# Attention with a routed expert layer on one core: the token-placing counts moved by a step, and the experts every 6 steps instead of every 7

## The chip, the core and the metric

The kernel runs on one core of a Trainium2 chip. Times are device microseconds of one execution. The engines named here are PE (TensorE, matrix products), DVE (VectorE), ACT (ScalarE), POOL (GpSimd, which here issues the indirect DMAs) and SP (SyncE, which issues the other DMAs). Each engine executes its own instruction list in order; semaphores order work between engines.

## The reference

The input x is 8 sequences of 256 tokens of 128 features. The output is x + attention(norm(x)) + experts(norm(x)).

```python
x = L0_attn_x
xn = _layernorm(x, axis=-1)
# attention: 16 heads of width 8, causal, softmax, output projection
h = xn @ W1 + b1 ; q, k, v = split(h)
w = softmax(tril(q @ k.T / sqrt(8)))
attn = (w @ v) @ Wp + bp
# experts: each of 8 experts takes its 512 best-scoring tokens of 2048
scores = softmax(xt @ wg, axis=-1)
top_scores, sel = top_k(scores.T, 512)
routed = xt[sel] * top_scores
h = silu(routed @ w1) * (routed @ w3)
out = zeros_like(xt).at[sel].add(h @ w2)
return x + attn + out
```

## The kernel before, in words

After a start in which x is normalized and turned, the kernel is one loop of 96 **steps**: 8 sequences (n) of 12 steps (s). Step g is 12n + s. In a step PE makes one *nat* unit (scores with queries on the partitions, `nat_unit`, lines 1205 to 1212, of a sequence 11 steps ahead, so the last nat unit stands in step 84) and one *tr* unit (scores with keys on the partitions, `tr_unit`, lines 1228 to 1235). DVE reduces the nat unit to row maxima (`max_unit`, line 887), ACT takes the exponential of the tr unit (`exp_unit`, line 683), and in steps 1, 4, 7 and 10 PE multiplies with v (`pv`, line 1256). Through one more bank, `misc_ps`, go the smaller jobs, each in a fixed step s: q and k projection of a later sequence in 0, transposed maxima in 2 and 8, transposed outputs in 4 and 11, the projection of the output in 9, v in 10. nat and tr have two banks each, so PE may be two units ahead of DVE or ACT.

For the experts the 512th largest score of each expert is found bit by bit (one bit a step up to step 19). Then come DVE's chains that turn this limit into positions: `mark_tokens` (lines 933 to 939) in step MARK, `rank_tokens` (942 to 951) in step RANK, `place_rows` and `spread_rows` (954 to 968) in steps PLACE and SPREAD, `take_meta` (970 to 978) in step SLOT_META. Between them PE sums over partitions with tiny products: `count_marked` (lines 1162 and 1163) waits for the first chain and releases the second, `count_taken` (1167 and 1169) waits for the second and releases the third, `slot_rows` (1175) waits for the third and releases `take_meta`. POOL makes `rank_e` (line 562) from the second chain's result.

Every expert e then has stages at fixed steps, counted from FIRST_EXPERT + SPACING * e by the table of offsets:

```python
FIND, SCALE, TURN, GATE_UP, GATED, DOWN, SCATTER = -2, 5, 6, (7, 9), (8, 10), 11, 12

def expert_at(n, s, stage):
    e, r = divmod(STEPS * n + s - FIRST_EXPERT - stage, SPACING)
    return e if r == 0 and 0 <= e < NE else None
```

- FIND: PE `slot_ranks` (line 1189) into `ff_ps[1]`, the bank named `up_ps`; DVE `find_tokens` (lines 983 to 989), which comes early in DVE's step. PE waits for `hid_up` of the expert two before, since that expert's `up` product used the same bank.
- offsets 0 to 3: POOL `gather` (line 540), four indirect DMAs.
- SCALE: DVE `scale_rows` (line 998). TURN: PE `turn_rows` (line 1282) into `ff_ps[1]`, after `scaled_up`; ACT `take_rows` (line 654).
- GATE_UP: PE `gate_up` for each half of the hidden width (lines 1296 and 1298), gate into `ff_ps[0]`, up into `ff_ps[1]`; ACT `tanh` (line 697). GATED: DVE `gated` (lines 1023 and 1027), the first thing in DVE's step.
- DOWN: PE `down` (line 1305) into `ff_ps[0]`; ACT `take_y` (line 662); SP loads the weights of expert e + 2 into the freed slot.
- SCATTER and the three steps after it: POOL `scatter` (line 552), four indirect DMAs that add into an array in device memory. The first waits for `y_free` and for all four of the expert before.

With 25 + 7e the stages fall on these remainders of a period of 7 steps: FIND and SCALE (of the expert before) share a step, TURN is in the next step, then gate and up, a step between, gate and up, a step between, down. POOL issues in step order, gathers ahead of scatters within a tile number.

At the end, SP waits for the last scatter, loads the sums (line 442), DVE adds them to the attention result (lines 1017 and 1073) and SP stores the output (line 445).

Of the kernel before, what the change touches and what calls it, by code (L numbers as in the profile page):

```python
# [18 lines left out]
def attention_moe_block(nc, x, w_qk, b_qk, w_v, b_v, w_p, b_p, w_gate, w1, w3, w2, out):  # L19
# [27 lines left out]
    with ExitStack() as ctx:  # L47
# [228 lines left out]
        STEPS = 12  # L276
# [5 lines left out]
        BIT_STEPS = (1,) * 20  # L282
        assert LEAD_BITS + sum(BIT_STEPS) == BITS

        MARK, RANK, PLACE, SPREAD, SLOT_META = 20, 21, 22, 22, 23
        FIRST_EXPERT = 25
        SPACING = 7

        FIND, SCALE, TURN, GATE_UP, GATED, DOWN, SCATTER = -2, 5, 6, (7, 9), (8, 10), 11, 12

# [1 line left out]
# [4 lines that stand above are left out]
# [6 lines left out]
        def nat_at(n, s):  # L302

            u = STEPS * n + s + LEAD
            return divmod(u, STEPS) if u < STEPS * B else None
# [4 lines left out]
        def bits_at(n, s):  # L310
            g = STEPS * n + s
            done = LEAD_BITS + sum(BIT_STEPS[:g])
            return range(done, done + sum(BIT_STEPS[g:g + 1]))
# [136 lines left out]
        def _(pool):  # L450
# [105 lines left out]

            for n in range(B):
                for s in range(STEPS):
                    if STEPS * n + s == RANK:

                        pool.wait_ge(taken_up, 1)
                        pool.tensor_tensor(rank_e[:], rank[:].unsqueeze(1).broadcast_to([P, NE, P]),  # L562
                                           sel_exp[:].unsqueeze(2).broadcast_to([P, NE, P]),
                                           ALU.mult).then_inc(rank_e_up, 1)
                    for tile in range(SLOT_TILES):
                        if expert_at(n, s, tile) is not None:
                            gather(expert_at(n, s, tile), tile)
                        if expert_at(n, s, SCATTER + tile) is not None:
                            scatter(expert_at(n, s, SCATTER + tile), tile)
# [508 lines left out]
        def _(pe):  # L1078
# [283 lines left out]
            for n in range(B):  # L1362
                for s in range(STEPS):
                    if nat_at(n, s):
                        nat_unit(*nat_at(n, s))
                    tr_unit(n, s)
                    for k in bits_at(n, s)[:1]:
                        count_bit(k)
                    for key in misc_uses(n, s):
                        fill_misc(key)  # L1370
                    if s == 1 and n > 0:
                        pv(n - 1, 3)
                    if s in (4, 7, 10):
                        pv(n, s // 3 - 1)
                    for k in bits_at(n, s)[1:]:
                        count_bit(k)
                    if expert_at(n, s, FIND) is not None:
                        slot_ranks(expert_at(n, s, FIND))
                    if expert_at(n, s, TURN) is not None:
                        turn_rows(expert_at(n, s, TURN))  # L1380
                    if expert_at(n, s, DOWN) is not None:
                        down(expert_at(n, s, DOWN))
                    for c in range(HC):
                        if expert_at(n, s, GATE_UP[c]) is not None:
                            gate_up(expert_at(n, s, GATE_UP[c]), c)
                    g = STEPS * n + s
                    if g == MARK:
                        count_marked()
                    if g == RANK:
                        count_taken()  # L1390
                    if g == SPREAD:
                        slot_rows()
            pv(B - 1, 3)
            for key in LAST_USES:
# [36 lines left out]
```

## Time and profile before

| | value |
|---|---|
| three runs | 253.48, 256.28, 261.11 us (median 256.28) |
| the profiled execution | 253.16 us, of which the span from first to last instruction is 251.4 us |
| PE busy | 196.0 us, 78% of the span |
| DVE busy | 162.0 us, 64% |
| ACT busy | 123.6 us, 49% |
| POOL busy | 101.7 us, 40% |
| chain that ended last | PE 44%, DVE 28%, ACT 8%, issue 7%, POOL 5%, DMA 4% |
| mean granted TensorE clock | 0.87 of full speed |

Busy time of PE is modelled for pipelined products and overlaps from one to the next; what ends a wait says more than a share. The chain of waits goes back from the last instruction to what released it. A row of the timeline has the start, the duration, engine, line, operation, output and inputs, the count, and in brackets the idle time of the engine before it with what ended it.

### The profile page before, as it was taken

To read this page: it belongs to the slowest core of one execution; us is meant where nothing else is said; L and a number is where in the kernel's file an instruction comes from. 1 tells how busy PE (TensorE), PEld (TensorE's weight loads), DVE (VectorE), ACT (ScalarE), POOL (GpSimd) and SP (SyncE) were. 2 spreads that over 40 slices of the span, in tenths; PEclk is the share of its full clock that TensorE was granted. 3 is DMA by queue.
4 is the path that set the end of the run, shared out by engine and by line. 5 is a ranking of instruction groups with operands and counts; after the bars stand their busy time and mean duration, and the time that the engine had idled before them with its cause. 6 is when DMAs were issued, how large, how long until landed. Compare 5 with 4: busy or idle time off the path is not lost.

```text
span 251.4 us, 5057 instructions
## 1 busy us (share of the span) xinstructions
PE 196.0 (78%) x1833; PEld 136.8 (54%) x1833; DVE 162.0 (64%) x459; ACT 123.6 (49%) x277; POOL 101.7 (40%) x104
## 2 busy tenths in 40 slices
PE   6478767887766886985998877969869959999860
PEld 2368435655544663574475564657555835866530
DVE  4994886686687777457565757755774575854023
ACT  8642445786662444544453554435544533555720
POOL 6830042000003155108828628568258387371800
PEclk9975555599796879998899999997999997999995
DMA  6123433526265134215645417454364364030366
GB/s 196 26 63 123 130 114 120 155 74 205 74 182 169 63 102 118 72 31 129 143 122 89 112 54 151 108 134 82 83 163 73 69 151 80 14 35 11 33 154 190
DMA packets 30076, 26.36 MB, mean 105 GB/s; under 512 B 3460, under 2 KB 27172, under 8 KB 29988
## 3 DMA queue, kind: packets, MB, share of 16 engines
q1 hardware_dynamic: 24420, 21.72, 28.9%
q0 software_dynamic: 5632, 4.33, 12.6%
q8 instruction: 14, 0.23, 0.4%
q14 instruction: 10, 0.08, 0.1%
HBM read 18.29 MB, written 8.45 MB: 106 GB/s over the span
## 4 chain that ended last, share of the span: by engine, by line
PE 44%; DVE 28%; ACT 8%; issue 7%; POOL 5%; DMA 4%; POOLq 1%; DVEq 0%; ACTq 0%
PE pv_ps L1256 6%; PE gate_ps L1296 6%; DVE row_m L887 6%; PE gate_ps L1305 5%; PE up_ps L1298 3%; POOL expert_sum L552 3%; ACT sides L675 3%; DMA expert_sum<-y_sb,tok_index 3%; DVE before L983 2%; DVE tok_local L987 2%; PE up_ps L1282 2%; PE nat_ps L1210 2%; DVE qk_rest L789 2%; PE gate_ps L1112 2%; DVE xg_scaled L998 2%
## 5 line engine op out<-in xcount | busy, mean ns | idle before, releaser
L683 ACT ACTIVATE probs<-tr_ps 128x512 f32<-128x512 f32 x96 | 56.2, 593 | 39.6 <-PE tr_ps L1235 22.4
L552 POOL DMA_INDIRECT expert_sum<-y_sb,tok_index x32 | 51.1, 1598 | 54.3 <-ACT y_sb L662 47.0
L887 DVE TENSOR_REDUCE row_m<-nat_ps 128x2 f32<-128x512 f32 (+1 forms) x96 | 65.2, 683 | 6.8 <-PE nat_ps L1212 5.2
L540 POOL DMA_INDIRECT xg<-token_table,tok_index x32 | 33.3, 1039 | 20.3 <-DVE tok_index L989 11.1
L1256 PE MATMUL pv_ps<-probs,v_aug 128*32 128x128 f32 (+1 forms) x512 | 30.0, 356 | 0.5 <-ACT probs L683 0.5
L1023 DVE SCALAR_TENSOR_TENSOR silu<-tanh_g,gate_ps 128x512 f32<-128x512 f32 x16 | 11.0, 687 | 25.9 <-ACT tanh_g L697 25.8
L1210 PE MATMUL nat_ps<-k_aug,q_aug 72*128 72x128 bf16 x128 | 25.1, 247 | 0.9 <-DVE row_m L887 0.5
L1212 PE MATMUL nat_ps<-k_aug,q_aug 128*128 128x128 bf16 x128 | 25.4, 249 | 0.0
L1228 PE MATMUL tr_ps<-q_aug,k_aug 128*128 128x128 bf16 x128 | 23.3, 235 | 1.5 <-DMA q_aug<-mT 1.1
L1230 PE MATMUL tr_ps<-q_aug,k_aug 75*128 75x128 bf16 x128 | 23.3, 234 | 0.0
L1256 PEld LDWEIGHTS pv_ps<-probs,v_aug 128*32 128x32 f32 x512 | 14.1, 115 | 10.9 <-issue 2.7
L1296 PE MATMUL gate_ps<-xgT,w_sb 128*128 128x512 f32 x32 | 19.1, 681 | 0.3 <-ACT xgT L654 0.2
L1210 PEld LDWEIGHTS nat_ps<-k_aug,q_aug 72*128 72x128 bf16 x128 | 13.4, 110 | 8.4 <-issue 5.3
L1298 PE MATMUL up_ps<-xgT,w_sb 128*128 128x512 f32 x32 | 17.5, 629 | 0.0
L562 POOL TENSOR_TENSOR rank_e<-rank,sel_exp 128x1024 bf16<-128x1024 f32 x1 | 1.9, 1892 | 38.6 <-DVE taken L951 38.6
L1212 PEld LDWEIGHTS nat_ps<-k_aug,q_aug 128*128 128x128 bf16 x128 | 14.2, 111 | 4.3 <-issue 4.0
L1305 PE MATMUL gate_ps<-w_sb,hid 128*128 128x128 f32 x128 | 16.2, 280 | 0.1
L983 DVE TENSOR_TENSOR before<-up_ps,slot_local 128x512 bf16<-128x512 f32 x8 | 5.5, 691 | 15.9 <-PE up_ps L1189 15.9
L1305 PEld LDWEIGHTS gate_ps<-w_sb,hid 128*128 128x128 f32 x128 | 15.0, 192 | 1.2 <-DVE hid L1027 0.6
L697 ACT ACTIVATE tanh_g<-gate_ps 128x512 f32<-128x512 f32 x16 | 9.6, 597 | 11.7 <-PE gate_ps L1296 11.6
L1282 PE MATMUL up_ps<-ident,xg_scaled 128*128 128x128 f32 x32 | 5.8, 308 | 11.9 <-DVE xg_scaled L998 11.9
L1205 PE MATMUL nat_ps<-k_aug,q_aug 128*128 128x128 bf16 x128 | 13.9, 238 | 1.3 <-DMA q_aug<-zero 1.0
(202 smaller groups left out, 369.2 us busy)
## 6 DMA issues: line engine op xcount, KB each, us to landing
q_aug<-qk_parts SPq DMA_DIRECT2D x48, 96.0 KB
k_aug<-qk_parts SPq DMA_DIRECT2D x48, 96.0 KB
qk_parts<-qk_parts_sb SPq DMA_DIRECT2D x24, 128.0 KB
w_sb<-w SPq DMA_DIRECT2D x24, 128.0 KB, 2.2
token_table<-xn SPq DMA_DIRECT2D x4, 272.0 KB, 2.9
x_nat<-x SPq DMA_DIRECT2D x4, 256.0 KB, 3.6
expert_sum<-x SPq DMA_DIRECT2D x4, 256.0 KB, 3.3
xg<-token_table,tok_index POOLq DMA_INDIRECT x32, 2.7
```

Source lines behind the costliest of these rows:

```text
L540: pool.indirect_dma_start(out=xg[:, e % 2, s, :], out_offset=None, in_=table[:, :], in_offset=bass.IndirectOffsetOnAxis(ap=tok_index[:, e, ...
L552: pool.indirect_dma_start(out=acc[:, :], out_offset=bass.IndirectOffsetOnAxis(ap=tok_index[:, e, s:s + 1], axis=0), in_=y_sb[:, e % 2, s, ...
L683: act.activation(probs[:, s % 6, :], tr_ps[s % 2][:], ACT.Exp).then_inc(exp_up, 1)
L887: dve.tensor_reduce(dst, nat_ps[v % 2][:].rearrange("p (h k) -> p h k", h=heads), AX_X, ALU.max).then_inc(nat_max, 1)
L1210: pe.matmul(ps[:, c * S:c * S + P], q_aug[0:KS, p, h, P:S], k_aug[0:KS, p, h, 0:P], start=True, stop=True)
L1212: ins = pe.matmul(ps[:, c * S + P:(c + 1) * S], q_aug[0:KC, p, h, P:S], k_aug[0:KC, p, h, P:S], start=True, stop=True)
L1228: pe.matmul(ps[:, c * S:c * S + P], k_aug[0:KC, p, h, 0:P], q_aug[0:KC, p, h, 0:P], start=True, stop=True)
L1230: ins = pe.matmul(ps[:, c * S + P:(c + 1) * S], k_aug[0:KM, p, h, 0:P], q_aug[0:KM, p, h, P:S], start=True, stop=True)
L1256: ins = pe.matmul(pv_ps[32 * c:32 * c + 32, u * P:S], v[:, u, at:at + 32], probs[:, unit, off:off + S - u * P], start=(r == 0 and u == 0), ...
L1296: pe.matmul(ff_ps[0][:], w1_sb[:, e % 2, c * P:(c + 1) * P], xgT[:], start=True, stop=True).then_inc(ff_full, 1)
L1298: pe.matmul(ff_ps[1][:], w3_sb[:, e % 2, c * P:(c + 1) * P], xgT[:], start=True, stop=True).then_inc(ff_full, 1)
L1305: ins = pe.matmul(ff_ps[0][:, s * P:(s + 1) * P], hid[:, c, s * P:(s + 1) * P], w2_sb[:, e % 2, c, :], start=(c == 0), stop=(c == HC - 1))
```

## The change

The steps of the chains are spread out: MARK stays in step 20, RANK goes from 21 to 22, PLACE and SPREAD from 22 to 24, SLOT_META from 23 to 26. PE's counts and POOL's product are issued one step after DVE's chain. FIRST_EXPERT goes from 25 to 28 and SPACING from 7 to 6. The offsets of the stages inside an expert stay. So stages of expert e move from 25 + 7e + offset to 28 + 6e + offset: the last expert's scale goes from step 79 to 75 and its down from 85 to 81, while the first expert's scale goes from 30 to 33. The number of instructions on each engine is the same.

```diff
-        MARK, RANK, PLACE, SPREAD, SLOT_META = 20, 21, 22, 22, 23
-        FIRST_EXPERT = 25
-        SPACING = 7
+        MARK, RANK, PLACE, SPREAD, SLOT_META = 20, 22, 24, 24, 26
+        FIRST_EXPERT = 28
+        SPACING = 6
...
-                    if STEPS * n + s == RANK:
+                    if STEPS * n + s == RANK + 1:
 
                         pool.wait_ge(taken_up, 1)
                         pool.tensor_tensor(rank_e[:], ...
...
-                    if g == MARK:
+                    if g == MARK + 1:
                         count_marked()
-                    if g == RANK:
+                    if g == RANK + 1:
                         count_taken()
-                    if g == SPREAD:
+                    if g == SPREAD + 1:
                         slot_rows()
```

The remainders of a period of 6 are now: TURN 0, first gate and up 1, second gate and up 3, FIND (of the expert two on) together with the second GATED 4, SCALE (of the next) together with DOWN 5. As 28 is 4 beyond a multiple of 12 and 6 divides 12, every stage always meets the same two values of s: FIND 2 and 8, DOWN and SCALE 3 and 9, TURN 4 and 10, gates 5 and 11, 7 and 1.

## Rows read from the trace of the kernel before

**Rows 1.** Waits of PE, 86 to 231 us: who for whom, total us, times, longest.

```profile
PE up_ps L1282 <- DVE xg_scaled L998: 11.9, 7, 2.8
PE misc_ps L1270 <- DVE qk_rest L789: 6.3, 4, 2.7
```

**Rows 2.** One expert's period in the chain of waits: start, us, what.

```profile
181.41 1.98 PE gate_ps L1305 x16
...
184.10 0.70 DVE before L983
...
186.31 0.65 DVE xg_scaled L998
...
187.00 0.65 PE up_ps L1282 x4
...
189.95 0.86 PE up_ps L1298 x2
...
191.27 0.23 PE misc_ps L1270 x2
```

**Rows 3.** First and last start of the scalings and of the copies of y.

```profile
L998 DVE TENSOR_TENSOR xg_scaled<-xg x8: 678/680/714, 97.4 to 217.7; 128x512 f32<-128x512 f32 x8
L662 ACT ACTIVATE y_sb<-gate_ps x8: 597/597/597, 112.2 to 230.7; 128x512 f32<-128x512 f32 x8
```

**Rows 4.** Stretches: us, busy time and instructions of each engine, PE clock, DMA.

```profile
core 0: us, PE busy (x) PEld busy (x) DVE busy (x) ACT busy (x) POOL busy (x), PEclk, DMA share, GB/s
110.00:216.00 106.00, 88.12 (x838) 61.52 (x837) 67.88 (x141) 48.50 (x99) 62.67 (x48) 0.95 0.47 105
...
117.30:122.00 4.70, 4.62 (x20) 2.74 (x21) 2.44 (x5) 2.52 (x5) 3.79 (x4) 0.64 0.56 106
```

**Rows 5.** Timeline of ACT: the exponentials of steps 20, 24, 30, 86, 95.

```profile
72.86 0.60 ACT L683 ACTIVATE probs<-tr_ps 128x512 f32<-128x512 f32 x1 [1.13 <-PE tr_ps L1235]
...
84.24 0.60 ACT L683 ACTIVATE probs<-tr_ps 128x512 f32<-128x512 f32 x1 [0.75 <-PE tr_ps L1230]
...
93.99 0.60 ACT L683 ACTIVATE probs<-tr_ps 128x512 f32<-128x512 f32 x1 [0.26 <-PE tr_ps L1230]
...
231.24 0.59 ACT L683 ACTIVATE probs<-tr_ps 128x512 f32<-128x512 f32 x1
...
239.87 0.60 ACT L683 ACTIVATE probs<-tr_ps 128x512 f32<-128x512 f32 x1 [0.52 <-PE tr_ps L1235]
```

**Rows 6.** Waits of PE at the counts, 73 to 86 us.

```profile
PE up_ps L1167 <- DVE taken L951: 1.7, 1, 1.7
PE up_ps L1162 <- DVE gt_eq L939: 1.4, 1, 1.4
```

**Rows 7.** Timeline: tanh, silu and hid of one half of an expert.

```profile
189.99 0.60 ACT L697 ACTIVATE tanh_g<-gate_ps 128x512 f32<-128x512 f32 x1 [1.21 <-PE gate_ps L1296]
...
190.62 0.69 DVE L1023 SCALAR_TENSOR_TENSOR silu<-tanh_g,gate_ps 128x512 f32<-128x512 f32 x1 [1.61 <-ACT tanh_g L697]
191.34 0.69 DVE L1027 SCALAR_TENSOR_TENSOR hid<-silu,up_ps 128x512 f32<-128x512 f32 x1
```

**Rows 8.** POOL: first and last scatter of an expert, its landing, a gather.

```profile
130.59 1.62 POOL L552 DMA_INDIRECT expert_sum<-y_sb,tok_index  x1 [4.73 <-ACT y_sb L662]
...
138.92 1.58 POOL L552 DMA_INDIRECT expert_sum<-y_sb,tok_index  x1 [0.30 <-issue]
140.81 1.02 POOL L540 DMA_INDIRECT xg<-token_table,tok_index  x1 [0.31 <-issue]
...
DMA to landing us min/median/max: 3.0/3.9/4.6
```

**Rows 9.** Timeline of the end: the last projection, the sums, the output.

```profile
244.69 2.16 DVE L1017 TENSOR_TENSOR result<-result,sums 128x1024 f32<-128x1024 f32 x3 [1.75 <-DMA sums<-expert_sum]
...
245.45 0.28 PE L1331 MATMUL misc_ps<-bias_rows,ones_row 3*128 3x128 bf16 x1
...
246.77 0.42 DVE L1073 TENSOR_TENSOR result<-misc_ps,sums 128x256 f32<-128x256 f32 x1
```

## The prediction, made before the changed kernel was run

> **What bounds the kernel now.** I read the page first: PE is busy for 78% of the span, DVE for 64%, nothing is full. So the question is which waits end last, and the next view is the chain of waits and, inside it, one expert's period [rows 2]. There a pattern comes back seven times: PE multiplies down (181.41, 1.98 us), reaches `slot_ranks` almost at once, DVE then works through `find_tokens` (from 184.10), a maximum and the scaling (186.31), and only then does PE turn the rows (187.00). From 184.10 to 187.00 DVE holds the chain, 2.9 us, and PE has one step's products to fill it. The table of PE's waits puts a total on it: 11.9 us in 7 waits for the scaling, 1.7 us each; the next is 6.3 us in 4 waits at the transposed maxima [rows 1]. In the middle PE is busy for 88.12 of 106 us, DVE for 67.88, ACT for 48.50, POOL for 62.67 [rows 4]: the loop is PE with waits in it. The copies of y run from 112.2 to 230.7 us, seven periods in 118.5, so one period of 7 steps takes **16.93 us** [rows 3]. After the last of them come the steps 86 to 95 without experts, 0.96 us each (231.24 to 239.87 in nine) [rows 5], and the tail.
>
> **The clock.** The stretch from 117.30 to 122.00 us was granted 0.64 of full speed, a mixture of 1.2 and 2.4 GHz [rows 4], and it begins where PE had waited its longest, 2.8 us, for the scaling [rows 1]. The stretch cost about (1 - 0.64) * 4.7 = 1.7 us of PE's time.
>
> **Part A, the counts.** Now PE stands still at the end of steps 20 and 21 for 1.4 and 1.7 us until DVE's chain is through [rows 6], with a step's scores queued behind. A step later, PE has a whole step's nat and tr units to make meanwhile, and DVE no longer waits for PE in the next step. Nothing of DVE's chains gets shorter. Both waits at zero save 3.1 us. But experts start 3 steps later: a step without expert work costs (93.99 - 84.24)/6 = 1.6 us there [rows 5] (one find included), so 3 steps cost 4.9 us. POOL's product moves with the second chain and has until the first FIND, four steps on, which hides it; uncovered it would put off the first find only. The chains of 2 to 2.5 us on DVE are longer than a step of PE's, so I keep a fifth of the waits. The first scaling comes later by 4.9 - 2.7 = **+2.2 us**. Bounds: 4.9 if no wait goes; 0 if DVE's other work spreads well too (steps 20 to 23 took (84.24 - 72.86)/4 = 2.85 us each against 1.6 [rows 5], 5 us of surplus to win).
>
> **Part B, first scaling to first y.** It takes 97.4 to 112.2 us now [rows 3], the same six steps after: no change.
>
> **Part C, the period.** From 16.93 us:
> - One step fewer in each period. Its attention work is not gone, only moved behind the last expert, where part D charges it. What leaves the period is PE's share, 0.96 us, with a nat unit more: 1.0. Upper bound 1.6, the price of a step that waits.
> - The wait at the turn. FIND now stands one step before SCALE and two before TURN. Between `slot_ranks` and `turn_rows` PE has down, 1.98 us [rows 2], two steps of scores, and a `pv`, over 3.5 us of work, against DVE's 2.9 plus one maximum, some 3.5. I take the whole 1.7 away. Below: half, 0.8, if DVE is behind.
> - The slow clock. Of eight periods three have such a stretch, 5 us in seven periods or 0.7 each; I take half, 0.35, as the wait ahead of it goes.
> - A new wait. `slot_ranks` shares its step with the second `gated` of the expert two before, whose bank it overwrites. Hid is written 190.62 + 0.69, then 0.69 more, by 192.03 us, while the gate products ended at 189.95: 2.1 us [rows 7, 2]. PE has the up products (0.86) and one step's scores and the transposed maxima (190.81 to 191.50, 0.69) in that time [rows 2], so 0.55 us is left: +0.6.
> - The waits at the maxima, 0.6 to 0.9 a period, may go as well, since the stages always meet the same s; this depends on how DVE falls behind in steps 0 and 1, so they are in the range only.
>
> Sum: 16.93 - 1.0 - 1.7 - 0.35 + 0.6 = 14.5 us. Seven periods: 101.5 against 118.5, **-17.0 us**.
>
> Is there another engine that allows no 14.5? DVE's 67.88 us in 106 [rows 4] is 11 in a period, and gets less by a maximum. POOL is nearer. Its order becomes gather, scatter, gather, scatter, as expert e scatters in the very steps in which e + 2 gathers. From the first scatter to the last there are 8.33 us with two gathers between [rows 8]; now three, each 1.02 + 0.3: 9.65. The next expert's first scatter waits for the landing, 3.9 us (3.0 to 4.6) after issue [rows 8], and some 0.3. So POOL allows a period of **13.9 us**, 13.0 to 14.6. The last gather of e + 2 is issued 8.3 us after y of e and needs about 2.7 more; the scaling that needs it comes about a period less one step after that y, at 12 to 13. It fits, with 1 to 2 us to spare. 14.5 stands, just above POOL's floor.
>
> SP's queue: the weights of e + 2 are now loaded in steps with s 3 or 9, behind the maxima of 2 and 8 and ahead of the parts of 6 to 8, which need them a few steps later. SP waits for `down` there and stands still until PE is in that step, as now; I charge nothing. If that cover is gone, a tr unit waits for its q and k.
>
> **Part D, after the last y.** It is now in step 81, not 85. Four steps more behind it, three with nat units at up to 1.6 us and one at 0.96: **+5.8 us**. The lower bound is 4 * 0.96 = 3.8.
>
> **Part E, the tail.** Now the sums arrive at 244.69 and DVE adds until 246.77, though PE's last projection is through at 245.73; the last addition starts at 246.77 [rows 9]. When the last scatter is over long before, the sums lie ready and the last addition starts at 245.8 counted alike: **-1.0 us**. Not more, since the attention's own tail (last exponential at 239.87 to 245.73) stays.
>
> Sum: 2.2 - 17.0 + 5.8 - 1.0 = **-10.0 us** on the profiled execution's 253.16, which gives 243.1. That execution is 3.1 us below the median of the three runs (256.28), as runs scatter; a median after would stand above its profile too, so I add half: **244.7 us**.
>
> **Rule against row.** The trace has slow clock behind the long waits, and I let half of it go. The Trainium skill, "TensorE: Matmul & The Clock Gate", section "A second HAM failure mode: psum-queue depth-cycling", says that short idles between groups of matmuls, repeated, can by themselves make the clock swing between its two levels. By that rule the new short wait of each period would buy such a stretch each time, and the sum would be the third rival's below; by the row the slow stretch stands behind a wait of 2.8 us, five times the new one [rows 1, 4], and the sum stays.
>
> **The rivals.**
> - *R1, additive* (0.18). A step carries what it carries, and denser packing only moves work: the wait at the turn reappears as one at `slot_ranks` or at down. For it: DVE's path find, maximum, scaling is not shortened. Against: it has two PE steps and down beside it now. Period 16.93 - 1.0 = 15.9, seven periods -7.2; with 2.2, 5.8 and -1.0 that is -0.2, and with A at 4.9 +2.5. Time 253 to 257.
> - *R2, POOL* (0.12). Landings at their longest, 4.6 us, or gathers delayed by scatters, hold the scaling: period 14.6 to 15.6, so -16.3 to -9.3 in C, and 244 to 252. The sign would be a wait of DVE's scaling for gathered rows, of which there is none to see now.
> - *R3, the new wait* (0.12), slower than before. Place: PE at `slot_ranks`. DVE comes to the second `gated` only after the maximum and, in step 1, the q and k rest, 1.4 us late; the wait is 0.55 + 1.4 = 2.0 instead of 0.6, and the clock falls behind it every time, 1.7 us. Period 16.93 - 1.0 - 1.7 - 0.7 + 2.0 + 1.7 = 17.2, seven +1.9; sum +8.7, time 262 to 263. It decides from a period of 15.9 on (no gain), and from 16.7 on the kernel is over 2% slower. Against: while PE makes gate and up, 1.9 us, DVE has nothing else to do.
> - The change does what its diff says: the steps are constants.
>
> **Numbers.** The forecast (0.58): periods 13.4 (everything small goes, POOL's lower floor) to 15.3, time 236 to 250. Range: 236 to 257, which takes in R1 and R2 and leaves out R3 and the small rest below. A measurement of this kernel tells about 2% (5.1 us) from no change. Faster by more: the forecast and most of R2, 0.65. Within: R1 and the rest, 0.23. Slower: R3, 0.12.
>
> **What would show it.** Right: PE's wait for the scaling nearly gone from the table of waits; the copies of y 14 to 15 us apart; the last of them near 216 us; the last scatter landed some 5 us before the last projection, so that DVE's last addition waits for PE and not for the sums; waits at the counts under 0.5 us each; a wait at `slot_ranks` for hid of about half a microsecond. Wrong: a wait of DVE for gathered rows (R2), stretches at half clock behind `slot_ranks` (R3), or periods of 16 us with PE's waits in other places (R1). If the first scaling comes later than 102 us, part A is wrong.

## The result

The changed kernel takes **235.16 us** (median of 4; 234.5 to 240.8) against 256.71 us. The ratio to the kernel before is **0.919, with an interval of 0.910 to 0.928**; executions in a disturbed state are left out of it. Measured again beside three other kernels it was 0.921 (0.911 to 0.930). The prediction, 244.7 us with a range from 236 to 257, forecast the sign but not the time: the gain is 21.5 us where 12.0 were forecast, and the time lies 0.8 us below the range.

| profiled execution | before | changed | difference | forecast |
|---|---|---|---|---|
| time | 253.16 | 234.99 | -18.2 | -10.0 |
| start to first scaling | 97.4 | 98.2 | +0.8 | +2.2 (A) |
| first scaling to first y | 14.8 | 13.3 | -1.5 | 0 (B) |
| seven periods, first y to last y | 118.5 | 99.2 | -19.3 | -17.0 (C) |
| last y to last exponential | 9.1 | 12.9 | +3.8 | +5.8 (D) |
| last exponential to the end of the span | 11.5 | 9.6 | -1.9 | -1.0 (E) |

The first lines show where the scalings and the copies of y lie, to be held against [rows 3]. Each line gives the shortest, median and longest duration in ns, then the start of the first and of the last:

```profile
L998 DVE TENSOR_TENSOR xg_scaled<-xg x8: 680/691/693, 98.2 to 197.9; 128x512 f32<-128x512 f32 x8
L662 ACT ACTIVATE y_sb<-gate_ps x8: 597/597/597, 111.5 to 210.7; 128x512 f32<-128x512 f32 x8
```

(210.7 - 111.5)/7 is 14.17 us a period, against 16.93. Next come PE's waits from 86 to 231 us, against [rows 1], and those at the counts, 70 to 86 us, against [rows 6] (who waited for whom, us in total, times, longest):

```profile
PE up_ps L1282 <- DVE xg_scaled L998: 4.7, 5, 2.7
PE up_ps L1189 <- DVE hid L1027: 3.6, 6, 0.6
...
PE misc_ps L1270 <- DVE qk_rest L789: 0.7, 1, 0.7
```

```profile
PE gate_ps L1175 <- DVE meta_e L967: 1.5, 1, 1.5
PE up_ps L1167 <- DVE taken L951: 0.6, 1, 0.6
```

The wait for the scaling fell from 11.9 to 4.7 us, and 2.7 of these are one wait at the very end. The new wait at `slot_ranks` is there, in six periods at 0.6 us, as forecast, and the one at the maxima, 6.3 us before, is down to 0.7. What DVE and POOL wait for has changed in kind. The waits of DVE from 86 to 215 us, then those of POOL over the span:

```profile
DVE xg_scaled L998 <- DMA xg<-token_table,tok_index: 9.0, 5, 4.3
```

```profile
POOL expert_sum L552 <- DMA expert_sum<-y_sb,tok_index: 13.3, 6, 4.2
...
POOL expert_sum L552 <- ACT y_sb L662: 4.8, 2, 4.4
```

Before, POOL waited for y ahead of every expert's first scatter, eight times (one of them is in [rows 8]); now in six periods it waits for the landing of the scatter before, and DVE's scaling waits for gathered rows, 4.3 us for the last expert. On the chain that ended last POOL has 21% where it had 5%, the indirect DMAs 13% where all DMAs had 4%. One period of POOL in the timeline, start, duration and what it waited for:

```profile
143.19 1.59 POOL L552 DMA_INDIRECT expert_sum<-y_sb,tok_index  x1 [1.21 <-DMA expert_sum<-y_sb,tok_index]
...
152.74 1.59 POOL L552 DMA_INDIRECT expert_sum<-y_sb,tok_index  x1 [0.30 <-issue]
154.64 0.99 POOL L540 DMA_INDIRECT xg<-token_table,tok_index  x1 [0.31 <-issue]
157.43 1.59 POOL L552 DMA_INDIRECT expert_sum<-y_sb,tok_index  x1 [1.81 <-DMA expert_sum<-y_sb,tok_index]
```

First scatter to last is 9.55 us, last to the next expert's first 4.69, a loop of 14.24 us. That is rival R2's place, and the floor that the prediction put at 13.9. The last two lines have the clock of the two stretches that matter, steps 20 to 33 and from the first scaling to the last y (columns as in [rows 4]):

```profile
74.40:98.20 23.80, 17.27 (x224) 12.32 (x225) 20.71 (x59) 12.25 (x27) 6.82 (x6) 1.00 0.44 131
98.20:210.70 112.50, 102.58 (x979) 70.50 (x976) 79.28 (x164) 56.89 (x116) 72.06 (x56) 1.00 0.50 107
```

No half-speed stretch is left in either, in this execution.

### The profile page after: what moved, and what is told of

Same layout as the page of the kernel before. It is cut to its first block, busy times and chain, and to the rows that moved or that the text cites. A ratio compares the mean times of both kernels' runs of the same rounds, so it can differ in the third digit from the quotient of the medians.

```text
span 233.2 us, 5057 instructions
## 1 busy us (share of the span) xinstructions
PE 192.1 (82%) x1833; PEld 132.7 (57%) x1833; DVE 161.1 (69%) x459; ACT 123.3 (53%) x277; POOL 100.5 (43%) x104
## 3 DMA queue, kind: packets, MB, share of 16 engines
q0 software_dynamic: 5632, 4.33, 14.1%
## 4 chain that ended last, share of the span: by engine, by line
PE 31%; POOL 21%; DMA 13%; DVE 13%; issue 11%; ACT 9%; SPq 1%; POOLq 0%; ACTq 0%; DVEq 0%
POOL expert_sum L552 12%; DMA expert_sum<-y_sb,tok_index 9%; POOL xg L540 6%; PE pv_ps L1256 5%; ACT sides L675 3%; DVE row_m L887 3%; PE gate_ps L1112 3%; PE gate_ps L1296 2%; PE gate_ps L1305 2%; PE misc_ps L1329 2%; PE nat_ps L1092 2%; PE tr_ps L1235 1%; PE up_ps L1132 1%; DMA xg<-token_table,tok_index 1%; PE nat_ps L1210 1%
## 5 line engine op out<-in xcount | busy, mean ns | idle before, releaser
L552 POOL DMA_INDIRECT expert_sum<-y_sb,tok_index x32 | 50.7, 1583 | 25.4 <-DMA expert_sum<-y_sb,tok_index 13.3
L540 POOL DMA_INDIRECT xg<-token_table,tok_index x32 | 32.5, 1017 | 28.1 <-DVE tok_index L989 19.5
L1256 PE MATMUL pv_ps<-probs,v_aug 128*32 128x128 f32 (+1 forms) x512 | 28.7, 344 | 0.5 <-ACT probs L683 0.5
L1210 PE MATMUL nat_ps<-k_aug,q_aug 72*128 72x128 bf16 x128 | 23.7, 237 | 1.8 <-DVE row_m L887 1.4
L1212 PE MATMUL nat_ps<-k_aug,q_aug 128*128 128x128 bf16 x128 | 23.9, 238 | 0.0
L1228 PE MATMUL tr_ps<-q_aug,k_aug 128*128 128x128 bf16 x128 | 22.1, 225 | 0.8 <-DMA q_aug<-mT 0.8
L1230 PE MATMUL tr_ps<-q_aug,k_aug 75*128 75x128 bf16 x128 | 22.1, 225 | 0.0
L1296 PE MATMUL gate_ps<-xgT,w_sb 128*128 128x512 f32 x32 | 18.0, 645 | 0.9 <-ACT xgT L654 0.9
L697 ACT ACTIVATE tanh_g<-gate_ps 128x512 f32<-128x512 f32 x16 | 9.6, 597 | 14.6 <-PE gate_ps L1296 14.6
L1212 PEld LDWEIGHTS nat_ps<-k_aug,q_aug 128*128 128x128 bf16 x128 | 13.5, 105 | 5.4 <-issue 5.3
L1298 PE MATMUL up_ps<-xgT,w_sb 128*128 128x512 f32 x32 | 16.3, 592 | 0.0
L1305 PEld LDWEIGHTS gate_ps<-w_sb,hid 128*128 128x128 f32 x128 | 14.9, 192 | 0.5 <-DVE hid L1027 0.2
L1205 PE MATMUL nat_ps<-k_aug,q_aug 128*128 128x128 bf16 x128 | 13.6, 234 | 1.6 <-DMA q_aug<-zero 0.8
L1228 PEld LDWEIGHTS tr_ps<-q_aug,k_aug 128*128 128x128 bf16 x128 | 12.8, 101 | 1.3 <-DMA q_aug<-mT 0.9
L1235 PE MATMUL tr_ps<-q_aug,k_aug 128*128 128x128 bf16 x128 | 12.9, 226 | 0.0
```

What stands on the lines that cost most here:

```text
L540: pool.indirect_dma_start(out=xg[:, e % 2, s, :], out_offset=None, in_=table[:, :], in_offset=bass.IndirectOffsetOnAxis(ap=tok_index[:, e, ...
L552: pool.indirect_dma_start(out=acc[:, :], out_offset=bass.IndirectOffsetOnAxis(ap=tok_index[:, e, s:s + 1], axis=0), in_=y_sb[:, e % 2, s, ...
L1210: pe.matmul(ps[:, c * S:c * S + P], q_aug[0:KS, p, h, P:S], k_aug[0:KS, p, h, 0:P], start=True, stop=True)
L1212: ins = pe.matmul(ps[:, c * S + P:(c + 1) * S], q_aug[0:KC, p, h, P:S], k_aug[0:KC, p, h, P:S], start=True, stop=True)
L1228: pe.matmul(ps[:, c * S:c * S + P], k_aug[0:KC, p, h, 0:P], q_aug[0:KC, p, h, 0:P], start=True, stop=True)
L1230: ins = pe.matmul(ps[:, c * S + P:(c + 1) * S], k_aug[0:KM, p, h, 0:P], q_aug[0:KM, p, h, P:S], start=True, stop=True)
```

## The experiments

The theory was the prediction's: the wait for the scaling, with the slow clock behind it, is what goes, because FIND has a step of its own ahead of SCALE. Rivals: the gain is that a step left the period; it is the moved counts; it is which steps s the stages meet; and POOL's loop is the new bound. There are twelve runs, two of them repeats, all on the scale of about 256 us for the kernel before. "Period" is (last y - first y)/7 of the profile. It is a mean, and with a first expert at 28 and 6 steps a period the first five take 13.9 us each in changed_again, period_and_phase, counts_in_step, half_scatters and both runs of gathers_first, 14.1 in the first profile of the changed kernel and 14.2 in find_beside_scale. What sets these kernels apart lies in the last two periods, the last above all: 13.4 us in gathers_first and half_scatters, 16.2 and 16.9 in the two profiles of the changed kernel, 17.4 in find_beside_scale, 18.5 in counts_in_step, 19.1 in period_and_phase.

| run | median us | ratio, interval | period us |
|---|---|---|---|
| kernel before | 256.7 | | 16.93 |
| changed kernel | 235.2 | 0.919 (0.910 to 0.928) | 14.17 |
| chains_only_s7 | 253.9 | not settled (single times 248.9 to 255.2 us) | 16.66 |
| first26_s7 | 255.6 | 1.010 (1.000 to 1.021) | 16.56 |
| find_early_s7 | 237.9 | 0.925 (0.914 to 0.935) | 14.50 |
| period_only_s6 | 250.0 | 0.975 (0.964 to 0.987) | 14.66 |
| phase_of_25 | 245.1 | 0.959 (0.948 to 0.970) | 14.56 |
| period_and_phase | 238.1 | 0.929 (0.924 to 0.935) | 14.50 |
| find_beside_scale | 237.2 | 0.929 (0.923 to 0.935) | 14.50 |
| counts_in_step | 242.7 | 0.947 (0.942 to 0.952) | 14.40 |
| half_scatters | 234.8 | 0.908 (0.900 to 0.915) | 13.53 |
| gathers_first | 233.4 | not settled (single times 228.4 to 235.2 us) | 13.53 |
| changed_again | 236.0 | 0.921 (0.911 to 0.930) | 14.16 |
| gathers_first_again | 231.4 | 0.905 (0.897 to 0.914) | 13.53 |

### The find apart from the scaling, at a period of 7: find_early_s7 and its control

```diff
-        FIRST_EXPERT = 25
+        FIRST_EXPERT = 26
-        FIND, SCALE, TURN, GATE_UP, GATED, DOWN, SCATTER = -2, 5, 6, (7, 9), (8, 10), 11, 12
+        FIND, SCALE, TURN, GATE_UP, GATED, DOWN, SCATTER = -3, 5, 6, (7, 9), (8, 10), 11, 12
```

> The kernel before (period 7, chains and counts as they were) with FIND one step earlier (offset -3) and the first expert at 26 instead of 25, so that the find has a step of its own ahead of the scaling. Theory: the wait for the scaling (11.9 us in 7) nearly goes, the period falls from 16.9 to 14.9 to 15.4 us and the time to 241 to 246 us, though no step leaves the period. Rival, that the gain is that a step left the period: no more than 3 us faster than before.

The control, first26_s7, has the first of the two edits alone.

> The kernel before with the first expert at 26 and nothing else: the control to the run with the find a step earlier, which also started at 26. Theory, the find's own step made that run's gain: periods 16.5 to 17.3 us, PE waits 9 us or more for the scaling, 254 to 259 us. Rival, the shift by one step did it: 238 to 245 us.

At a period of 7 one constant is worth most of the change: 237.9 us with the find a step earlier, 255.6 without. The control's wait of PE for the scaling, 98 to 225 us, and its copies of y:

```profile
PE up_ps L1282 <- DVE xg_scaled L998: 13.1, 6, 2.6
```

```profile
L662 ACT ACTIVATE y_sb<-gate_ps x8: 597/597/598, 117.3 to 233.2; 128x512 f32<-128x512 f32 x8
```

The same with the find apart, the waits from 86 to 225 us:

```profile
PE up_ps L1282 <- DVE xg_scaled L998: 3.3, 5, 0.9
```

```profile
L662 ACT ACTIVATE y_sb<-gate_ps x8: 597/597/598, 116.6 to 218.1; 128x512 f32<-128x512 f32 x8
```

The period falls from 16.56 to 14.50 us, by 2.06; the prediction had 1.7 for the wait and 0.35 for the clock. How it divides shows in the stretch from first scaling to last y, here the control's and then the other's:

```profile
100.60:233.20 132.60, 116.55 (x1071) 80.09 (x1072) 84.54 (x175) 61.96 (x127) 72.27 (x56) 0.94 0.43 92
```

```profile
102.80:218.00 115.20, 108.76 (x1068) 75.47 (x1069) 83.56 (x175) 62.19 (x129) 70.99 (x55) 1.00 0.49 108
```

The stretch is 17.4 us shorter. PE waits 9.8 us less for the scaling (13.1 against 3.3), and is busy 7.8 us less with the same products, at a clock of 1.00 instead of 0.94: the clock's part is nearly as large as the wait's. From first y to last y alone PE is busy 4.8 us less and idle 9.6 us less, which is 0.69 and 1.37 us a period. The profile of find_early_s7 is its slowest time of four (240.79 us), but the clock was full in the stretch used here.

I had expected 241 to 246 us and a period of 14.9 to 15.4, and both came out lower. The theory stands, the size was low, and the rival that a step must leave the period falls.

### The wait put back at a period of 6: find_beside_scale

```diff
-        FIND, SCALE, TURN, GATE_UP, GATED, DOWN, SCATTER = -2, 5, 6, (7, 9), (8, 10), 11, 12
+        FIND, SCALE, TURN, GATE_UP, GATED, DOWN, SCATTER = -1, 5, 6, (7, 9), (8, 10), 11, 12
```

> The changed kernel with FIND one step later (offset -1), so that it again shares its step with SCALE, as in the kernel before, with the period of 6 kept. Theory: the wait of PE for the scaling comes back, some 1.7 us a period, and with it the period goes from 14.2 to 15.5 to 16 us and the time to 244 to 248 us. Rival, that the period is set by POOL's loop alone (scatter, landing, next scatter): the wait comes back inside the same 14.2 us, and the time stays within 2 us of 235. A third: gathers start a step later and the scaling waits for them, over 2 us each.

Measured 237.2 us: the theory's 244 to 248 is missed, and the rival POOL is met but for 0.2 us. The waits of PE, and of DVE for gathered rows, 86 to 225 us:

```profile
PE up_ps L1282 <- DVE xg_scaled L998: 8.6, 7, 2.5
```

```profile
DVE xg_scaled L998 <- DMA xg<-token_table,tok_index: 9.4, 5, 4.2
```

The wait for the scaling is there for seven of the eight experts, 1.2 us each, 8.6 us against 4.7 in the changed kernel, and the time is only 1 to 2 us longer. PE's table of waits shows why: with the find a step later `slot_ranks` no longer shares its step with the second `gated`, and the wait there, 3.6 us in the changed kernel, is gone. In the first five periods PE waits 3.6 us for the scaling and not at all at `slot_ranks`; in the changed kernel it was 1.3 and 3.0 us, and the five take 70.8 us against 70.3 (69.3 in changed_again). One wait stands in for the other. So the find's place decides at a period of 7, where it has to pay no second wait; at 6 it hardly matters. My rival had POOL's loop hide the wait. POOL's loop is as long as before (it waits for landings in six periods, 12.2 us), so it may have a part, but this kernel with the gathers first was not run, and that share is not shown. The third rival, over 2 us of waiting for gathered rows each time, is not met: 9.4 us in 5, as in the changed kernel.

### Which part carries what: the chains, the period, the phase

chains_only_s7 is the changed kernel with `SPACING = 7`.

> The changed kernel with its period put back to 7 steps: chains spread, counts a step later, first expert at 28, so this is part A alone. The last expert's down is then in step 88 and its last scatter in step 92. If the gain is the period's (my theory), periods of y stay at 16.9 us, and this is no faster than the kernel before: part A gives -0.7 us to the first scaling as measured, +2.2 by my prediction, and the last y lies 3 steps later, so the scatters end the program: 254 to 260 us. If the gain comes from the moved counts (rival), it is nearer 240 us.

Period 16.66, median 253.9 us, single times from 248.9 to 255.2. The period stays where it was, as expected; how much the moved counts bring at a period of 7 is not settled by this run, 3 us by the median and 8 by its fastest time. The other way round, period_only_s6 is the kernel before with `SPACING = 6`:

> The kernel before with its period alone set to 6 steps, first expert at 25, the chains and the counts where they were. Theory: nearly all of the gain is here. Periods of y near 14.2 us as in the changed kernel, PE's waits at the counts (1.4 and 1.7 us) as before, experts done 3 steps earlier, with more light steps behind them: 234 to 239 us. Rival, that spreading the chains matters as much: 244 us or more. A second rival: which s the stages meet matters, since 25 meets s = 5 and 11 where 28 meets 2 and 8; then periods differ from 14.2 by over 0.5 us.

250.0 us, against the 234 to 239 that I expected. So neither the period nor the chains alone make the change. Of the two rivals of that text the time fits the first, chains that matter as much; the uneven periods point to the second, the **phase**, that is, which steps s the stages meet. Two kernels tell it from the chains. phase_of_25 is the changed kernel with `FIRST_EXPERT = 31`, which is 25 plus one period:

> The changed kernel with the first expert at 31 instead of 28: period 6, chains and counts as changed, but the experts meet the same s (5 and 11 for the first step, 8 and 2 turned round for the gates) as with the first expert at 25. Theory, phase: periods alternate between 12.5 and 18 us as with the period alone, PE waits for DVE's outputs ahead of the q and k projection, mean period 14.8 to 15.2 us; 3 steps later besides: 244 to 250 us. Rival, the phase is nothing and the chains made the difference between 250 and 235 us: periods of 14.2 us, 237 to 239 us.

period_and_phase is the kernel before with `FIRST_EXPERT = 28` and `SPACING = 6`:

> The kernel before with first expert at 28 and period 6, chains and counts where they were (steps 20 to 23). It differs from the run of the period alone in the phase only, and from the changed kernel in the chains only. Theory, after the first four runs: the phase is what the period alone lacked. Experts that meet s = 2, 8 for the find and 11, 5 for the gates keep PE's q and k projection in s = 0 clear of DVE's outputs. So periods near 14.2 us and 235 to 239 us. Rival, that the moved counts carry the other 15 us of the changed kernel: 247 us or more.

245.1 and 238.1 us: it is the phase. With the phase of 25 the first copies of y come alternately 18 and 12.5 us apart, chains spread or not; here three of phase_of_25 in ACT's timeline and its largest wait of PE, 98 to 225 us:

```profile
120.93 0.60 ACT L662 ACTIVATE y_sb<-gate_ps 128x512 f32<-128x512 f32 x1 [1.14 <-PE gate_ps L1305]
138.86 0.60 ACT L662 ACTIVATE y_sb<-gate_ps 128x512 f32<-128x512 f32 x1 [0.95 <-PE gate_ps L1305]
151.35 0.60 ACT L662 ACTIVATE y_sb<-gate_ps 128x512 f32<-128x512 f32 x1 [1.14 <-PE gate_ps L1305]
```

```profile
PE misc_ps L1098 <- DVE o_nat L1008: 7.0, 3, 2.3
```

The mechanism, in DVE's timeline of phase_of_25 and then PE's:

```profile
133.16 0.69 DVE L983 TENSOR_TENSOR before<-up_ps,slot_local 128x512 bf16<-128x512 f32 x1 [0.49 <-PE up_ps L1189]
...
135.56 0.29 DVE L1008 TENSOR_TENSOR o_nat<-misc_ps,o_inv 128x128 f32<-128x128 f32 x1
```

```profile
135.91 0.70 PE L1098 MATMUL misc_ps<-xnT,wqk_sb 128*128 128x256 f32 x2 [2.33 <-DVE o_nat L1008]
```

The phase of 25 puts FIND on s = 11, where DVE has the find ahead of `take_o`; PE's q and k projection in s = 0 needs the bank that `take_o` frees, and waits 2.3 us. With 28, FIND falls on 2 and 8, and the wait is not in the table. period_only_s6 shows the same 7.0 us in 3 waits. Two periods together take 30.4 us here and 27.6 with 28; 2.3 of these 2.8 us are this wait. It comes three times only, so the mean period is only 0.4 us above the changed kernel's, below the 14.8 that I expected; of the 9 us between phase_of_25 and changed_again, 8.2 come with the first scaling (107.3 us against 99.1, three steps later), 2.8 in the periods, and the lighter end behind the last y gives some back. So the phase's own price is better read from the pair with equal chains, 250.0 against 238.1 us: there the first scaling to the first y took 18.5 us with 25 and 13.3 with 28. (phase_of_25 has its long stretches one period on, and took 13.6.)

From period_and_phase to the changed kernel there are 2 to 3 us left for the moved chains and counts together, about the size of a measurement's uncertainty, and not shown to be more than that.

### The counts back in DVE's steps: counts_in_step

```diff
-                    if g == MARK + 1:
+                    if g == MARK:
                         count_marked()
-                    if g == RANK + 1:
+                    if g == RANK:
                         count_taken()
-                    if g == SPREAD + 1:
+                    if g == SPREAD:
                         slot_rows()
```

POOL's product goes back to RANK in the same way.

> The changed kernel with PE's counts and POOL's product put back into the steps of DVE's chains (20, 22, 24), chains spread as changed. Theory: PE waits 1.4, about 2 and about 2 us at the three counts instead of 0, 0.6 and 1.5, so 3 us slower than the changed kernel, 237 to 239 us. Rival: the DVE work of those steps sets the time and PE's wait only changes place: within 1 us of 235.

242.7 us, 7 more than the changed kernel and 4 or more above what was expected. PE's waits from 73 to 225 us, and the stretch of steps 20 to 33:

```profile
PE gate_ps L1175 <- DVE meta_e L967: 1.9, 1, 1.9
PE up_ps L1162 <- DVE gt_eq L939: 1.4, 1, 1.4
...
PE up_ps L1167 <- DVE taken L951: 1.3, 1, 1.3
```

```profile
76.00:105.00 29.00, 20.55 (x224) 14.12 (x222) 20.96 (x59) 12.32 (x27) 6.78 (x6) 0.82 0.39 113
```

The three waits sum to 4.6 us against 2.1, about as expected (1.4, 2 and 2 against 2.1 in all); the stretch took 29.0 us against 23.8, and its clock was 0.82 against 1.00. The rest of the price goes with the clock that PE had in this stretch; whether the waits caused it is not shown, as the last section tells. With the chains spread and the counts left in their steps the kernel was slower than with neither touched (period_and_phase, 238.1 us).

### Is POOL the new bound: gathers_first, half_scatters, and two runs again

```diff
                     for tile in range(SLOT_TILES):
-                        if expert_at(n, s, tile) is not None:
-                            gather(expert_at(n, s, tile), tile)
+                        if expert_at(n, s, 0) is not None:
+                            gather(expert_at(n, s, 0), tile)
+                    for tile in range(SLOT_TILES):
                         if expert_at(n, s, SCATTER + tile) is not None:
```

> The changed kernel with the four gathers of an expert issued together in its first step, ahead of the scatters that share the steps, instead of one a step. Same number of DMAs. Theory: POOL's loop (gather, scatter, ... then the landing of the last scatter) sets the period of 14.2 us now. With the gathers issued while POOL waits for that landing, the loop is 3 * 1.88 + 3.9 + 0.3 = 9.9 us or POOL's own 4 * (1.29 + 1.89) = 12.7 us, DVE waits no more for gathered rows (9.0 us now), and the period falls to PE's, 13.2 to 13.7 us: time 228 to 232 us. Rival, PE or DVE is the bound and POOL's waits are covered: 234 to 236 us.

half_scatters leaves out the scatters of tiles 2 and 3, so that its output lacks these rows, and waits for the fewer landings:

> The changed kernel with two scatters an expert instead of four: the rows of tiles 2 and 3 are not added, so the output lacks them. Theory: POOL's loop is shorter by two scatters (3.8 us), no wait for a landing or for gathered rows is left, period 13.2 to 13.7 us, time 227 to 231 us. If PE or DVE is the bound: 234 to 236 us. If it beats the run with gathers issued first by over 2 us, POOL still costs something there.

Both have the same period, 13.53 us, and in both neither DVE waits for gathered rows nor PE for the scaling. The single times of gathers_first spread over 7 us, so this kernel and the changed one were run again on one chip:

> The kernel with an expert's four gathers issued together, once more. Its last two periods took 12.0 and 13.4 us against 12.7 and 16.2 of the changed kernel. Theory: POOL's loop, 14.2 us, falls behind PE's 13.8 by 0.4 us a period until the last gathers hold the scaling of the last expert; so 2.5 to 4 us faster than the changed kernel on the same chip, 231 to 233 us. Rival, no difference that can be measured: within 1 us.

> The changed kernel once more, on the chip of the three others. Theory: steps 20 to 33, in which the first profile had full clock and 23.8 us, swing with the granted clock from execution to execution (the same instructions took 26.7 and 27.9 us at 0.87 and 0.88 in two other kernels), so single times spread over 3 us and more, 234 to 238 us, median 235.5. Rival: they are as steady as the periods, and all times lie within 1 us.

**231.4 us against 236.0**, single times 228.4 to 235.5 and 232.7 to 237.6. Five of the six times of gathers_first_again lie below every one of changed_again. The version with gathers first beats both kernels, with the same number of DMAs. Its copies of y, and POOL's waits over the span (its lines are one further on):

```profile
L663 ACT ACTIVATE y_sb<-gate_ps x8: 597/597/599, 112.0 to 206.7; 128x512 f32<-128x512 f32 x8
```

```profile
POOL expert_sum L552 <- ACT y_sb L663: 5.7, 1, 5.7
...
POOL expert_sum L552 <- DMA expert_sum<-y_sb,tok_index: 2.5, 1, 2.5
```

The wait for landings went from 13.3 us in six to 2.5 in one, since POOL issues the gathers in that time. Over the first five periods changed_again and gathers_first_again go alike, 14.1 and 13.5 us in turn, 13.9 in the mean. The changed kernel's POOL loop is 14.2 us, so it falls behind by 0.3 to 0.4 a period, and only when its slack is used up do the last two experts pay: 13.0 and 16.8 us where gathers_first_again has 12.0 and 13.4, 4.4 us. Part of that is clock: in the last period of changed_again PE waits 2.2 us for the scaling, and the granted clock then falls, which makes PE 1.4 us busier than in gathers_first_again:

```profile
198.00:202.00 4.00, 3.76 (x15) 2.67 (x16) 1.93 (x5) 1.32 (x3) 2.18 (x2) 0.57 0.18 14
```

That half the scatters bring no shorter period than four with the gathers first says that then POOL no longer bounds the loop. That PE and DVE do is what is left by their waits; no run tried it.

The 228 to 232 us expected of gathers_first were met by the second run only, its periods in both. half_scatters had 13.53 us a period as expected, but 234.8 us where the theory said 227 to 231; by the time alone its rival, 234 to 236 us, would hold. Its steps 20 to 33 took 26.7 us instead of 23.8, which is 2.9 us of that gap (last section). changed_again was expected to swing with the clock of steps 20 to 33; its times do spread over 5 us, but its profile has that stretch at 1.00 and 23.6 us like the first one. The swing shows in gathers_first and its repetition instead (last section). Of the two kernels that the text compares, chains_only_s7 has its second find a step later in that stretch, so only the other, half_scatters, is like for like.

## Why the prediction was wrong

No single term carries the 9.5 us between 244.7 and 235.2. On the profiled execution the parts missed by 1.4 (A), 1.5 (B), 2.3 (C), 2.0 (D) and 0.9 us (E), all in the same direction, and the step from profile to median by 1.4. Part C came out that near because two larger errors in it nearly cancel. This is PE in the seven periods, before and changed, and then what its busy time and its table of waits give for them (rounded):

```profile
112.20:230.70 118.50, 100.62 (x970) 69.77 (x968) 76.50 (x158) 54.99 (x112) 69.47 (x52) 0.96 0.44 96
```

```profile
111.50:210.70 99.20, 89.89 (x859) 61.80 (x860) 69.15 (x142) 49.49 (x101) 68.53 (x52) 1.00 0.53 111
```

| seven periods, us | forecast | measured |
|---|---|---|
| PE busy: the step that left, and the clock | -9.5 | -10.7 |
| wait for the scaling | -11.9 | -5.9 (10.6 to 4.7) |
| waits at the maxima and at the q and k projection | 0, in the range only | -5.8 (4.6 + 1.2 to none) |
| new wait at `slot_ranks` | +4.2 | +3.0 |
| other waits | 0 | +0.2 |
| sum | -17.2 | -19.2 |

**The wait at the turn: the mechanism was right, its division was not.** Forecast 1.7 + 0.35 us a period; the pair at a period of 7 shows 2.06, but as 1.37 of waiting and 0.69 of clock. The 11.9 us are seven waits, and the first of them, 1.3 us, stands before the first y, in part B; I spread all seven over the periods. The wait would have gone by one constant alone, for 18 us at a period of 7. In the changed kernel it is not what decides: find_beside_scale has it, without the wait at `slot_ranks`, and takes 1 to 2 us more. What the Trainium skill's "TensorE: Matmul & The Clock Gate" says of waits between bursts (section "A second HAM failure mode: psum-queue depth-cycling") would have turned the 0.6 us at `slot_ranks` into slow stretches. The trace does not bear that out here: six such waits, and the stretch from 98.20 to 210.70 has a clock of 1.00.

**The clock: mis-sized.** The prediction let half of the slow clock go, 0.35 us a period; all of it went, 0.69 in the pair. It also read the place of one stretch wrongly. The one from 117.30 us begins behind a wait of 2.7 us at the transposed maxima, not behind one for the scaling (the kernel before):

```profile
116.87 0.27 PE L1270 MATMUL misc_ps<-ident,m_parts 128*24 128x128 bf16 x2 [2.72 <-DVE qk_rest L789]
117.38 0.76 PE L1282 MATMUL up_ps<-ident,xg_scaled 128*128 128x128 f32 x4 [0.23 <-DVE xg_scaled L998]
```

**The new wait: right.** +0.6 us a period forecast, 3.6 us in 6 measured, 3.0 of them in the seven periods.

**The step that left the period: right within 0.14 us.** Forecast -1.0. From find_early_s7 (7 steps, find apart) to gathers_first_again (6 steps, POOL out of the way), both at a clock of 1.00, PE's busy time falls by 0.86 us a period. The period falls by 0.97, from 14.50 to 13.53: the new wait, 3.0 us in seven periods, is paid for by what find_early_s7 still waited for the scaling (2.3) and at the maxima and the projection (1.9).

**The step that failed: the waits at the maxima and at the q and k projection.** They stood "in the range only", 0.6 to 0.9 us a period. They belonged in the sum: a period of 6 in steps of 12 locks the phase, and whether it locks them in or out could be read off the order of DVE's step. With 28 they are out: 0.7 us at the maxima where there were 6.3, and none at the projection where there were 2.4; in the seven periods alone 5.8 us went, 0.8 a period. One of the three slow stretches stood behind them too. With the phase of 25 the one at the projection is locked in, 7.0 us. This was also the larger omission in kind: with 25 instead of 28 the same sum would have given about the same 244.7 us, and the chip gave 250.

**POOL: R2's mechanism came, below its price.** I had the floor, 13.9 us, and let the period of 14.5 stand above it. The loop measured 14.2 and costs 0.64 us a period in the mean (14.17 against 13.53), in changed_again all of it in the last two periods, in the first profile 3.4 of 4.5 us. R2 had put the period at 14.6 to 15.6 us, more than was measured, but its sign was named, a wait of DVE for gathered rows, and it came: 9.0 us. It is why 4.7 us of PE's wait for the scaling are left: with the gathers first there is none. So part C had 0.95 us too little gain (14.48 against 13.53) and 0.64 not charged: 14.17 against 14.48, or 2.3 us in seven.

**Part A: the clock was left out.** Forecast +2.2 for the first scaling. From step 20 on it came after 23.8 us against 24.5, that is -0.7; another 1.5 us were lost ahead of step 20, where both kernels are alike. The prediction looked for the clock in the periods only, while the kernel before ran at 0.79 from step 20 to its first scaling:

```profile
72.86:97.40 24.54, 17.34 (x192) 12.76 (x190) 19.36 (x56) 10.38 (x22) 7.39 (x6) 0.79 0.39 112
```

Where gathers_first had a clock of 0.80 in steps 20 to 33, with the counts moved as well, it needed 27.0 us (last section). That would have been +2.5, near the forecast. So this term hangs on a clock that differs between executions, and its miss by one profile shows little. The sum has a slip besides: a fifth of 3.1 us kept leaves 2.5, not 2.7. The waits at the counts were 0.6 and 1.5 us, not under 0.5: the third chain, 2.5 us long, is longer than the one step hid.

**Part B: 0 forecast, -1.5 measured.** These six steps have waits too. Before, PE waited there 1.3 us for the scaling and 1.2 at the q and k projection; now it waits 0.6 at `slot_ranks`, and its busy time is the same to 0.1 us. period_only_s6 took 18.5 us with 25, period_and_phase 13.3 with 28.

**Part D: 5.8 against 3.8.** I priced three steps with nat units at 1.6 us, read off a stretch whose clock was 0.82 (84.24 to 93.99 us). All four cost what the lower bound said, 0.95 each.

**Part E: 1.0 against 1.9.** The timeline of the end:

```profile
223.56 0.60 ACT L683 ACTIVATE probs<-tr_ps 128x512 f32<-128x512 f32 x1 [0.52 <-PE tr_ps L1235]
...
226.55 2.15 DVE L1017 TENSOR_TENSOR result<-result,sums 128x1024 f32<-128x1024 f32 x3
...
228.97 0.28 PE L1331 MATMUL misc_ps<-bias_rows,ones_row 3*128 3x128 bf16 x1
229.36 0.42 DVE L1073 TENSOR_TENSOR result<-misc_ps,sums 128x256 f32<-128x256 f32 x1 [0.65 <-PE misc_ps L1331]
```

The last addition now waits for PE and not for the sums, as foreseen, and stands 5.8 us behind the last exponential instead of 6.9 [rows 9], near the forecast 1.0. The other 0.8 is between the start of the last addition and the end of the span: the last piece of the output is stored 0.7 us behind that start (230.1 us) where it was 1.5 (248.3), since the pieces ahead of it went out earlier. That store was not costed. SP starts loading the sums at 220.48 us, and the first piece takes 4.1 us at least, so it lies ready some 2 us ahead of DVE.

**The step from profile to median.** I added 1.6 us, half of what the first profile lay below its median. The changed kernel's profile, 234.99, is its median to 0.2. That is 1.4 us beside the 8.2 of the parts.

R1 and R3 fell by their times. What R1 says, that a wait reappears in another place, is seen on a small scale between the changed kernel and find_beside_scale, where the wait for the scaling and the one at `slot_ranks` stand in for each other. R3's sum has a slip: its terms give +8.9, not +8.7.

## What to carry to other kernels

Where a stage's results are needed a step later, look in the chain of waits at what the second engine does between the two: one constant that gave `find_tokens` a step of its own was worth 18 us here at a period of 7. At a period of 6, where it cost a new wait elsewhere, it was worth 1 to 2 us: price the wait that a move brings together with the one that it takes away. When work of period p is laid over a loop of period q and p divides q, it meets the same neighbours every time; list these neighbours for each possible start before choosing one, since two starts three steps apart differed by 12 us. And once the wait goes, work out the loop of every queue with its landings, take it as the new bound where it comes within half a microsecond, and issue the other transfers while the landing is waited for.

## What the runs showed of the hardware that I had not expected

The granted clock of steps 20 to 33 differs from execution to execution of one kernel. This is that stretch in the profile of gathers_first and in that of gathers_first_again, the same kernel:

```profile
72.70:99.70 27.00, 20.99 (x219) 14.55 (x218) 20.85 (x59) 12.11 (x27) 6.80 (x6) 0.80 0.42 123
```

```profile
75.00:98.80 23.80, 18.72 (x225) 13.11 (x225) 20.70 (x60) 12.38 (x27) 6.86 (x6) 0.93 0.43 122
```

27.0 us at 0.80 and 23.8 at 0.93. half_scatters, with the same work of PE and DVE there, took 26.7 us at 0.87, the changed kernel 23.8 and 23.6 at 1.00. The first five periods behind it took 13.5 to 14.5 us in all of them. A difference of 3 us between two single profiles of such a stretch need not be the effect of an edit; the 2 to 3 us of the moved chains are therefore left open in their size, as is the part of the clock in counts_in_step. What decides the clock in this stretch was not tried.

Behind the longer waits of the periods the clock is not settled by the wait either. In the kernel before, PE's waits of 2.7, 2.2 and 2.8 us (ending at 116.87, 169.33 and 204.69) were each followed by a slow stretch, the one of 2.25 us (ending at 187.00) was not. In the changed kernel the wait of 2.7 us at 198.67 left the clock at 1.00; in its second profile one of 2.2 us in the same place was followed by 0.57.
